# Rotary cross attention by pairs of heads, with each pair of queries turned twice, and products without use on TensorE around the stage

## The chip, the cores and the metric

The kernel runs on the 8 cores of one Trainium2 chip. Four sequences of 256 tokens are computed, each by two cores; the two cores of a sequence share nothing, and each owns one half of the tokens at the end. The metric is the device time of the slowest core, in microseconds, for one launch; a kernel's time is the median over its runs.

## The reference, cut to what matters

The program is a decoder of two layers: attention, cross attention and a feed-forward in the first, a Mamba-2 block, a cross attention with rotary positions and a mixture of experts behind an attention in the second. The change rewrites the rotary cross attention. With x (4, 256, 256) and a context of 256 x 128 for each sequence it is:

```
def apply_axial_rope(x, pos):                # 32 heads of 8, positions of 2 numbers in 0..1
    half = 2
    freqs = 10000.0 ** (-arange(half) / half)
    ang = pos[..., :, None] * freqs
    cos, sin = cos(ang)[:, :, None], sin(ang)[:, :, None]
    x1, x2 = pairs of neighbours of x
    return stack([x1 * cos - x2 * sin, x1 * sin + x2 * cos])

q = apply_axial_rope((layernorm(x) @ Wq).reshape(b, 256, 32, 8), pos)
k, v = split(ctx @ Wkv);  k = apply_axial_rope(k, pos)
w = softmax(einsum('bqhd,bkhd->bhqk', q, k) / sqrt(8))
x = x + einsum('bhqk,bkhd->bqhd', w, v) @ Wout + bout
```

## The kernel before

The stages follow one another: layer 0 (one stage), Mamba (`stage_mamba_1`), the rotary cross attention (`stage_cross_1`, which only calls `small_head_attention` with `rope=True`, L118), the attention (`stage_attention_1`), the experts (`stage_moe_1`). Between two of them `end_stage` (L56 to L61) makes all engines wait for one another. Inside a stage each engine has a list of instructions in the order of the code, and waits on semaphores; a wait holds everything behind it on that engine. The transfers that a stage starts with (`following.load`) are the weights of the stage after it.

**Head of the stage.** VectorE (DVE) makes the layer norm's moments, then the arguments of sine and cosine (L705 to L715), and only then the normalised x (L593). ScalarE (ACT) computes the sines (L545). TensorE (PE) projects the keys at once (L428), and turns the normalised x (L419) and projects the queries when it is there. The rotation (`take`, L633 to L637) is four instructions of VectorE. Products in bfloat16 would be too coarse, so every number of q and k is split in three bfloat16 parts: `high` on ACT (L528), `remainder` on DVE (L651), `middle` on ACT (L532), `low` on DVE (L656). The six places of the parts beside each other, with a first column that is kept for the row maximum, make 64 rows for a head; TensorE turns them, 8 heads at a time (`stack`, L440), and the turned stacks are copied to SBUF by DVE (keys, L678) and ACT (queries, L538). GpSimd (POOL) fills the constant places of these tiles (memsets, L323 to L330) while DVE works.

**Loop.** Units of 4 heads, each in two slots of 2 heads. Per slot: TensorE makes the scores (`scores`, L356) into one of two banks of PSUM, DVE takes the maxima (L604). The negated maxima of a unit are turned by TensorE (L410), copied by ACT (L516) and put by two DMAs of the SP queue (L300) into the first row of the query stacks. `LAG` = 4 units after the scores, TensorE makes them again, now shifted by the maximum and turned (L375), ACT takes the exponential (L503), TensorE sums the values (L392), and for each two units the result is copied (L509), turned back (L402) and divided (L611, L615).

**Tail.** The attended rows are turned (L419), copied (L521), projected (L428) and added to x (L685).

The attention stage begins with layer norm on DVE and POOL, the turn of the normalised x (L2390), its copy by ACT, and the projection of the keys (L2309) and queries (L2316). Its rotation is the three DVE instructions L2476 to L2479.

Of the kernel before, what the change touches and what calls it, by code (L numbers as in the profile page):

```python
# [12 lines left out]
P = 128  # L13
# [16 lines left out]
class Core:  # L30


    def __init__(self, nc, ctx):
# [6 lines left out]
        self.ident = self.sb("ident", [P, P])  # L40
        self.minus_half = self.sb("minus_half", [P, 64])
# [12 lines left out]
    def lasting(self, name):  # L54

        return self.nc.alloc_semaphore(name=name)  # L56

# [40 lines left out]
class RopeInputs:  # L98


    def __init__(self, core, ctx):
        sb = lambda n, s: core.sb("x1_" + n, s, F32, ctx)
        self.wq, self.wk, self.wv, self.wo = sb("wq", [P, KD, D]), sb("wk", [P, 1, D]), sb("wv", [P, 1, D]), sb("wo", [P, KD, D])
        self.bo, self.pos = sb("bo", [P, D]), sb("pos", [P, 2 * NT, 2])
        self.s_wq, self.s_wk, self.s_wv, self.s_late, self.s_pos = (
# [10 lines left out]


def small_head_attention(core, tag, nh, w, io, rope):  # L118

    nc, ps = core.nc, core.ps
    hd = D // nh
    PLACES = 6
    PITCH = 112 if hd == 16 else 64
    HG = P // PITCH
    KR = (1 + PLACES) * hd
    HV = 32  # L130
    UPB = nh // 4
    NU = B * UPB
    CU = 1 if rope else 2
    LAG = 4

    VU = 2 if rope else 1
    PB = 2 if hd == 16 else 1
    Q_AT = 6 if hd == 16 else 8
    V_AT = 14

    K_AT, NORM_AT, QUERY_AT = (0, 1, 2) if rope else (2, 0, 1)
    stack_at = lambda m, c: (Q_AT + 1 + 2 * c if m == 0 else Q_AT - 3 + c) if rope else Q_AT + 2 * c + m
    scale = float(hd) ** -0.5
    S_BANKS, T_BANKS, AV_BANK, TURN_BANK, RING_BANK = (0, 1), (2, 3), 4, 5 if rope else 4, 6
    base = lambda b: 2 * UPB * b - Q_AT - 2
    shut = lambda b: 2 * (UPB * (b + 1) - 1 + LAG + 3)
    FIRST, LAST = base(0), shut(B - 1) + 2


    rounds = {}  # L150
    for at in range(FIRST, LAST):
        for b in range(B):
            i = at - base(b)
            for kind, when in ((("norm", b), NORM_AT), (("q", b), QUERY_AT), (("k", b), K_AT), (("v", b), V_AT)):
# [12 lines left out]

    order = list(rounds)
    with ExitStack() as ctx:
        sb = lambda n, s, dt=F32: core.sb(tag + n, s, dt, ctx)  # L170
        sem = lambda n: core.sem(tag + n)
        KC = io["kv_blocks"]
        inputs = io["inputs"] if rope else None
        if rope:
            wq, wk, wv, wo, bo, pos, ctxT = inputs.wq, inputs.wk, inputs.wv, inputs.wo, inputs.bo, inputs.pos, io["ctxT"]
        else:
            wq, wk, wv, wo, bo = (sb(n, [P, k, D]) for n, k in (("wq", KD), ("wk", KC), ("wv", KC), ("wo", KD), ("bo", 1)))
            bo = bo[:, 0]
        ident16 = sb("ident16", [P, P], BF16)
        stats, mv, ve, rstd = core.stats, core.mv, core.ve, core.rstd  # L180
# [2739 lines left out]
```

## Time and profile before

| what | value |
|---|---|
| time, median of 3 runs | 378.68 us (377.69 to 378.73) |
| time of the profiled execution | 376.69 us |
| its span on the slowest core (core 3) | 374.9 us |
| spans of the 8 cores | 369.3 to 374.9 us |
| busy: PE, DVE, ACT, POOL | 301.4, 225.2, 182.3, 83.5 us |

The profile is that of core 3. Times inside it count from the first instruction of the span. The time of the execution is 1.8 us above the span of its slowest core, and 2.0 us below the median of the three runs. The granted clock of TensorE stands at 2.4 GHz (shown as 1.00) or at 1.2 GHz (0.50); a window between holds some of both. A busy TensorE is not a TensorE at its peak, since the ends of its products are modelled. From the timeline: the last projection of the Mamba stage begins at 158.87 and its last addition ends at 160.73, the rotary stage begins at 161.64 and ends with its addition at 235.07, and the attention stage begins at 236.0.

### The profile page before, as it was taken

The page shows a single profiled execution, that of the slowest core. Times are in us where ns is not written, and L with a number is a line of the kernel's source. Part 1 is how long each engine was busy: PE and PEld are TensorE (multiplying, and loading weights), DVE is VectorE, ACT ScalarE, POOL GpSimd, SP SyncE. Part 2 cuts the span into 40 slices and gives each one's busy share as a digit, 9 for nine tenths or more (in the row PEclk, how much of TensorE's full clock was granted, in tenths as well). Part 3 has the DMA queues.
Part 4 walks back from the last instruction along what each step waited for, and adds up shares of the span by engine and source line. Part 5 has one row for each costly group of instructions (what it writes and reads, how often), then busy time and mean ns, then how long its engine had stood idle before and what let it go on. Part 6 is the DMA issues. An engine that isn't in the chain of part 4 may idle for free. (4 is left out here: it accounts for less than half of the span.)

```text
span 374.9 us, 5308 instructions; the slowest of 8 cores (369.3 to 374.9 us)
## 1 busy us (share of the span) xinstructions
PE 301.4 (80%) x1857; PEld 222.2 (59%) x1857; DVE 225.2 (60%) x451; ACT 182.3 (49%) x371; POOL 83.5 (22%) x94
## 2 busy tenths in 40 slices
PE   2699899887499949825597987388999999499996
PEld 1475455656377747613342434274789998388885
DVE  2979967954237854486576701375775654488631
ACT  2446276254158863516234683012555665576641
POOL 2300000000104660061000000133376563114210
PEclk9989999999559987966556899686999999879999
DMA  7890000000210000059981000492000000299300
GB/s 203 235 335 7 8 2 6 0 2 0 60 41 0 0 2 2 0 144 249 327 305 49 2 2 0 126 319 108 0 3 2 1 2 0 73 323 328 120 0 14
DMA packets 14575, 31.85 MB, mean 85 GB/s; under 512 B 5158, under 2 KB 7766, under 8 KB 13526
## 3 DMA queue, kind: packets, MB, share of 16 engines
q1 hardware_dynamic: 14550, 31.52, 27.2%
q8 instruction: 15, 0.25, 0.3%
q14 instruction: 10, 0.08, 0.1%
HBM read 31.31 MB, written 0.18 MB: 84 GB/s over the span
## 5 line engine op out<-in xcount | busy, mean ns | idle before, releaser
L1062 PE MATMUL ps<-l_steps,l_ident 128*128 128x512 bf16 x135 | 33.5, 361 | 4.6 <-DVE l_steps L1495 2.9
L2418 ACT ACTIVATE a_prob<-ps,a_nmax 128x256 f32<-128x256 f32 x32 | 14.9, 471 | 24.2 <-DVE a_nmax L2484 24.2
L604 DVE TENSOR_REDUCE x_nmax<-ps 128x2 bf16<-128x512 f32 x32 | 20.6, 688 | 9.5 <-PE ps L356 9.5
L1495 DVE TENSOR_SCALAR l_steps<-l_scaled 128x1408 bf16<-128x1408 bf16 x45 | 22.7, 527 | 0.0
L1845 PE MATMUL ps<-m_ln_T,m_win 128*128 128x262 f32 x80 | 22.0, 425 | 0.0
L1062 PEld LDWEIGHTS ps<-l_steps,l_ident 128*128 128x128 bf16 x135 | 12.4, 97 | 15.0 <-DVE l_steps L1495 3.7
L503 ACT ACTIVATE x_probT<-ps 128x512 f32<-128x512 f32 x32 | 17.4, 595 | 6.6 <-PE ps L375 6.3
L2096 DVE SCALAR_TENSOR_TENSOR m_acc<-ps,m_conv_w,m_acc 128x256 f32<-128x256 f32 x40 | 17.7, 478 | 4.6 <-ACT m_acc L2002 4.2
L2500 DVE TENSOR_TENSOR a_probT_low<-ps,a_probT_high 128x512 fp32r<-128x512 f32 x16 | 11.1, 692 | 15.4 <-ACT a_probT_high L2445 15.2
L2281 POOL TENSOR_TENSOR a_prob<-a_prob,a_inv 128x512 f32<-128x512 f32 x16 | 17.2, 1074 | 10.0 <-DVE a_inv L2491 10.0
L1845 PEld LDWEIGHTS ps<-m_ln_T,m_win 128*128 128x128 f32 x80 | 16.5, 214 | 2.9
L356 PE MATMUL ps<-x_k_stacks,x_q_stacks 64*128 64x256 bf16 x64 | 12.7, 360 | 5.9 <-DVE x_nmax L604 4.1
L2635 POOL TENSOR_TENSOR e_gated<-e_gate,e_picked 128x512 f32<-128x512 f32 x8 | 10.2, 1272 | 29.4 <-ACT e_gate L2734 29.4
L2316 PEld LDWEIGHTS ps<-a_hT,a_wq 128*128 128x128 f32 x128 | 16.1, 203 | 0.8 <-issue 0.5
L2316 PE MATMUL ps<-a_hT,a_wq 128*128 128x128 f32 x128 | 16.5, 286 | 0.0
L2382 PE MATMUL ps<-a_wo,a_oT 128*128 128x256 f32 x64 | 16.2, 379 | 0.0
L956 POOL TENSOR_TENSOR row_rstd<-row_var,minus_half 128x2 f32<-128x2 f32 x3 | 2.3, 774 | 60.1 <-DVE row_var L1416 60.1
L2269 POOL CAST a_ident<-ident 128x128 bf16<-128x128 f32 x1 | 0.3, 289 | 65.4 <-POOLq L61 65.4
L2653 PE MATMUL ps<-e_weights_high,e_tT_high 128*128 128x512 f32 x32 | 14.4, 449 | 0.0
L2476 DVE TENSOR_TENSOR a_prod<-ps,a_wk_wv_rot 128x512 f32<-128x512 f32 x10 | 6.9, 690 | 12.2 <-PE ps L2316 6.5
L1797 POOL TENSOR_TENSOR m_conv<-m_acc 128x256 f32<-128x256 f32 x13 | 9.5, 729 | 20.7 <-DVE m_acc L2096 20.5
L2277 POOL TENSOR_TENSOR a_qT<-a_prod 128x512 f32<-128x512 f32 x8 | 10.7, 1343 | 13.7 <-DVE a_prod L2479 13.6
(370 smaller groups left out, 856.8 us busy)
## 6 DMA issues: line engine op xcount, KB each, us to landing
e_we<-in_experts SPq DMA_DIRECT2D x3, 1536.0 KB, 16.3
a_wq<-in_a_wq SPq DMA_DIRECT2D x8, 512.0 KB, 15.7
a_wo<-in_a_wo SPq DMA_DIRECT2D x8, 512.0 KB, 15.9
a_wq<-in_experts SPq DMA_DIRECT2D x2, 1536.0 KB, 11.7
a_wo<-in_experts SPq DMA_DIRECT2D x2, 1536.0 KB, 17.9
m_win<-in_m_winT SPq DMA_DIRECT2D x2, 1024.0 KB, 9.7
a_wk_wv_rot<-in_experts SPq DMA_DIRECT2D x1, 1536.0 KB, 23.7
l_w<-in_ffn_w SPq DMA_DIRECT2D x3, 352.0 KB, 6.8
```

The source lines that it names most:

```text
L356: mm = e.matmul(score_bank(n + i)[:, j * S:(j + 1) * S], stacks[0][r:r + PITCH, g, b * S + j * P:b * S + (j + 1) * P], stacks[1][r:r + PIT ...
L503: e.activation(probT[:, n % PT, :], shifted_bank(n), ACT.Exp).then_inc(s_ex, 1)
L604: e.tensor_reduce(nmax[:, c % 2, :, col], score_bank(n).rearrange("p (j k) -> p j k", j=2), AX.X, ALU.max, negate=True).then_inc(s_nm, 1)
L1062: mm = e.matmul(out, ident16[:], steps[:, n % RING, a:z], start=(k == 0), stop=False, skip_group_check=True)
L1495: e.tensor_scalar(steps[:, n % RING, :], scaled[:, m], NF4_FROM[k], side[1], side[0], ALU.mult)\
L1845: mm = e.matmul(bank_of(i)[kind], win[:, k, at:at + P], lnT[:, k], start=(k == 0), stop=(k == KD - 1))
L2096: ins = e.scalar_tensor_tensor(out, chan[:, :, HIST - back:WIDE - back], conv_w[:, c, TAPS - 1 - back:TAPS - back], part, ALU.mult, ALU.add)
L2281: e.tensor_tensor(prob[:, n % PR], prob[:, n % PR], inv[:, n % 2, :, None].to_broadcast([P, 2, S]), ALU.mult).then_inc(s_nrm, 1)
L2316: mm = e.matmul(bank_of(i)[:, j * P:(j + 1) * P], wq[:, k, h * P:(h + 1) * P], hT[:, k, OWN * P:T], start=(k == 0), stop=(k == KD - 1))
L2382: mm = e.matmul(ps[:, OUT, 0:D], oT[:, n % 2, j * P:(j + 1) * P], wo[:, 2 * n + j, :], start=(n == j == 0), stop=(n == NP - 1 and j == 1))
L2418: e.activation(prob[:, n % PR, j, :], heads(ps[:, SCORES[n % 2], :])[:, j, :], ACT.Exp, bias=nmax[:, n % 2, j:j + 1], accum_out=rsum[:, n ...
L2653: e.matmul(ps[:, bank, :], tH[:, k, :], of(wH, k), start=(k == 0), stop=False)
```

## The change

The two-fold function `small_head_attention` (L118 to L760) is gone; `stage_cross_1` is written anew.

- A step is a pair of heads. Both heads' parts lie beside each other, so that one turn of 128 x 128 makes 64 rows of each. The queries are turned first without the maximum (in groups of 4 pairs, `stack`), the scores are made, and DVE writes the negated maxima into the first column of the queries' parts; then the pair is turned a second time (`turn_with_maxima`) and ACT copies it over the first. The turn of the maxima, their copy and the 16 DMAs are gone.
- Scores have three banks of PSUM (0, 1, 5) where they had two. The shifted scores follow two steps behind the scores.
- The groups of values are of 4 heads where they were of 8. Queries are projected and split in two halves, so that the loop may begin with the first. The first half of the output projection is done inside the loop.
- The arguments, sines and cosines are made in the Mamba stage: 12 instructions on DVE right behind its layer norm, the sine on ACT (under the table that stands there for silu), one more on DVE.
- The memsets wait until the normalised x is made.
- `fill` multiplies the bfloat16 identity by itself, 512 columns, into a bank that nobody reads: 3 and 5 of them at the end of Mamba, 1, 3, 4, 4, 4 in the head of the rotary stage, 3, 2, 5 in its tail, 8 and 4 in the head of the attention stage, 46 in all.
- The bfloat16 identity lives in one place for all stages.

```
+    def fill(self, e, bank, n):
+        for _ in range(n):
+            e.matmul(self.ps[:, bank, :].rearrange("p (a c) -> p a c", c=P), self.ident16[:],
+                     self.ident16[:, None, :].to_broadcast([P, BANK // P, P]), start=True, stop=True)
...
             project(N - 2)
+            core.fill(e, SB, 3)
             project(N - 1)
+            core.fill(e, SB, 5)
...
+    SCORES, SHIFTED, AV, SMALL, TURN, K_BANK, V_BANK, Q_BANKS, OUT = (0, 1, 5), (2, 3), 4, 6, 7, 2, 3, (0, 4), (0, 1)
+    EXTRA = {0: ("stack", 0, 1), 1: ("stack", 1, 2), 2: ("stack", 1, 3), 3: ("stack", 0, 2), 4: ("stack", 0, 3)}
...
+            core.fill(e, 1, 4)
+            e.wait_ge(s_zero, 3)
+            stack(1, 0)
+            stack(1, 1)
+            core.fill(e, 1, 4)
+            stack(0, 0)
+            core.fill(e, 1, 4)
+            for i in range(LAST):
+                if i < NPAIR:
+                    scores(i)
+                if i == 1:
+                    stack(1, 2)
+                if 1 <= i <= NPAIR:
+                    turn_with_maxima(i - 1)
+                if 2 <= i < NPAIR + 2:
+                    shifted(i - 2)
+                if i in EXTRA and i != 1:
+                    stack(*EXTRA[i][1:])
+                if i >= 4 and i % 2 == 0:
+                    values(i // 2 - 2)
+                if i >= 5 and i % 2 == 1:
+                    turn_quad((i - 5) // 2)
+                if i == NPAIR - 3:
+                    turn_attended(0)
+                if i == NPAIR:
+                    project_out(0)
+            turn_quad(QUADS - 1)
+            core.fill(e, 5, 3)
+            turn_attended(1)
+            core.fill(e, 5, 2)
+            project_out(1)
+            core.fill(e, 5, 5)
...
+            for i in range(1, LAST):
+                if i <= NPAIR:
+                    copy_shifted(i - 1)
+                if i == 1:
+                    middle(0, 1)
+                if 5 <= i and i % 2 == 1:
+                    copy_group((i - 5) // 2)
+                if 2 <= i < NPAIR + 2:
+                    exps(i - 2)
...
+            core.fill(e, AV[0], 8)
             e.wait_ge(s_n, NT)
...
             mm.then_inc(s_tn, 1)
+            core.fill(e, AV[0], 4)
             e.wait_ge(s_hT, 1)
```

TensorE at the beginning of the loop, in the kernel before. `x_parts` are the split numbers, `x_k_stacks` and `x_q_stacks` the turned ones; the row that reads both of them with the keys first (L356) is the scores, with the queries first (L375) the shifted scores, and `x_nmax` are the maxima.

```order
L440 MATMUL ps<-x_ident,x_parts 128x128 x40
L356 MATMUL ps<-x_k_stacks,x_q_stacks 128x256 x8
L440 MATMUL ps<-x_ident,x_parts 128x128 x8
L356 MATMUL ps<-x_k_stacks,x_q_stacks 128x256 x4
L410 MATMUL ps<-x_ident,x_nmax 4x128 x2
L356 MATMUL ps<-x_k_stacks,x_q_stacks 128x256 x4
L440 MATMUL ps<-x_ident,x_parts 128x128 x8
L356 MATMUL ps<-x_k_stacks,x_q_stacks 128x256 x4
```

The same place now. L62 is `fill`, L1667 the first turn of the parts, L1689 the second with the maxima, L1679 the scores, L1701 the shifted scores.

```order
L62 MATMUL ps<-ident 128x512 x4
L1667 MATMUL ps<-ident,x_parts 128x128 x16
L62 MATMUL ps<-ident 128x512 x4
L1667 MATMUL ps<-ident,x_parts 128x128 x8
L62 MATMUL ps<-ident 128x512 x4
L1679 MATMUL ps<-x_k_stacks,x_q_stacks 128x256 x4
L1667 MATMUL ps<-ident,x_parts 128x128 x8
L1679 MATMUL ps<-x_k_stacks,x_q_stacks 128x256 x4
L1667 MATMUL ps<-ident,x_parts 128x128 x8
L1689 MATMUL ps<-ident,x_parts 128x128 x2
L1679 MATMUL ps<-x_k_stacks,x_q_stacks 128x256 x4
L1689 MATMUL ps<-ident,x_parts 128x128 x2
```

Ahead of the first scores stood 40 turns, and now 24 turns and 12 fills; the rest of the first turns went between the scores, and the second turns stand right behind the scores of the next pair.

DVE at the head of the rotary stage, before, from the sine's arguments to the first rotated keys:

```order
L715 TENSOR_SCALAR x_turns<-x_turns 128x64
L593 TENSOR_SCALAR x_ln_n<-x,row_moments,row_rstd 128x256 x2
L718 TENSOR_SCALAR x_trig_q<-x_trig 128x32
L633 TENSOR_TENSOR x_part<-ps,x_trig 128x512
L634 TENSOR_TENSOR x_part<-ps,x_trig 128x256
L635 TENSOR_TENSOR x_part<-ps,x_trig 128x256
L637 TENSOR_TENSOR x_raw<-x_part 128x512
```

And now (L1880 to L1884 are the rotation, L1933 takes the values, L1889 is `remainder`):

```order
L1882 TENSOR_TENSOR x_part<-ps,x_trig 128x128
L1884 TENSOR_TENSOR x_raw<-x_part 128x512
L1933 COPY x_v_b<-ps 128x64x8
L1889 TENSOR_TENSOR x_rest<-x_raw,x_parts 128x512
L1880 TENSOR_TENSOR x_part<-ps,x_trig_q 128x256
L1881 TENSOR_TENSOR x_part<-ps,x_trig_q 128x128
L1882 TENSOR_TENSOR x_part<-ps,x_trig_q 128x128
L1884 TENSOR_TENSOR x_raw<-x_part 128x256
```

The sine's arguments are gone from here, the values came up from the loop, and the queries are rotated in halves of 256 columns.

## Rows read from the trace of the kernel before

**Rows 1.** Windows of core 3: us; busy (count) per engine; granted clock; DMA share; GB/s
```profile
155.00:161.90 6.90, 4.54 (x20) 3.39 (x19) 2.20 (x5) 2.35 (x6) 0.00 (x0) 1.00 0.00 0
161.90:175.50 13.60, 6.54 (x16) 4.01 (x15) 10.56 (x27) 5.70 (x6) 7.07 (x8) 0.50 0.88 238
175.50:178.90 3.40, 1.05 (x16) 0.91 (x16) 2.42 (x6) 1.48 (x1) 0.00 (x0) 1.00 0.88 212
178.90:184.60 5.70, 2.92 (x24) 2.39 (x24) 3.45 (x6) 2.08 (x2) 0.00 (x0) 0.50 1.03 349
209.60:236.90 27.30, 19.69 (x204) 9.51 (x202) 8.64 (x25) 16.52 (x32) 0.29 (x1) 1.00 0.00 1
236.90:247.20 10.30, 6.73 (x22) 5.62 (x23) 3.15 (x9) 0.84 (x2) 1.36 (x2) 0.50 0.78 208
```

**Rows 2.** Timeline, Mamba's and the rotary stage's head: start, us, engine, line, operation [idle before]
```profile
105.55 0.17 DVE L2079 TENSOR_TENSOR m_dt_raw<-ps,m_bias_row 128x16 f32<-128x16 f32 x1 [3.91 <-PE ps L1927]
...
162.94 0.70 POOL L95 TENSOR_TENSOR row_rstd<-row_var,minus_half 128x2 f32<-128x2 f32 x1 [23.69 <-DVE row_var L85]
...
165.80 2.85 POOL L330 MEMSET x_v_b<- 128x3072 f32 x1
...
166.11 3.04 DVE L593 TENSOR_SCALAR x_ln_n<-x,row_moments,row_rstd 128x256 f32<-128x256 f32 x2
...
184.65 0.61 PE L356 MATMUL ps<-x_k_stacks,x_q_stacks 64*128 64x256 bf16 x4 [1.12 <-ACT x_q_stacks L538]
```

**Rows 3.** Groups by line and shape, 161 to 236: busy us, mean ns, idle before
```profile
L503 ACT ACTIVATE x_probT<-ps 128x512 f32<-128x512 f32 x32 | 17.4, 595 | 6.6 <-PE ps L375 6.3
...
L538 ACT ACTIVATE x_q_stacks<-ps 128x1024 bf16<-128x1024 bf16 x4 | 4.1, 1024 | 10.0 <-PE ps L440 10.0
...
L528 ACT ACTIVATE x_parts<-x_raw 128x1536 bf16<-128x1536 f32 x2 | 3.0, 1482 | 2.7 <-DVE x_raw L637 2.7
L516 ACT ACTIVATE x_nmaxT<-ps 4x256 bf16<-4x256 bf16 x8 | 2.9, 365 | 5.3 <-DMA x_q_stacks<-x_nmaxT 3.0 <-PE ps L410 2.1
...
L678 DVE COPY x_k_stacks<-ps 128x1024 bf16<-128x1024 bf16 x4 | 2.7, 685 | 0.5 <-PE ps L440 0.5
...
L532 ACT ACTIVATE x_parts<-x_rest 128x1024 bf16<-128x1024 f32 x2 | 2.1, 1056 | 1.5 <-DVE x_rest L651 1.5
```

**Rows 4.** Timeline, maxima and exponentials in the loop, and its last value sums
```profile
204.43 1.29 DVE L604 TENSOR_REDUCE x_nmax<-ps 128x2 bf16<-128x512 f32 x2 [0.49 <-PE ps L356]
204.86 1.09 ACT L503 ACTIVATE x_probT<-ps 128x512 f32<-128x512 f32 x2 [0.70 <-PE ps L375]
...
206.22 1.29 DVE L604 TENSOR_REDUCE x_nmax<-ps 128x2 bf16<-128x512 f32 x2 [0.49 <-PE ps L356]
...
209.25 1.29 DVE L604 TENSOR_REDUCE x_nmax<-ps 128x2 bf16<-128x512 f32 x2 [1.74 <-PE ps L356]
...
212.60 1.29 DVE L604 TENSOR_REDUCE x_nmax<-ps 128x2 bf16<-128x512 f32 x2 [0.38 <-PE ps L356]
...
227.75 1.07 PE L392 MATMUL ps<-x_probT,x_v_b 128*32 128x256 f32 x16 [0.17 <-ACT x_probT L503]
...
234.38 0.69 DVE L685 TENSOR_TENSOR x<-x,ps 128x512 f32<-128x512 f32 x1 [3.51 <-PE ps L428]
```

**Rows 5.** Timeline, head of the attention stage, and two instructions later in it
```profile
238.68 0.74 DVE L2505 TENSOR_SCALAR a_normed<-x,row_moments,row_rstd 128x256 f32<-128x256 f32 x2 [1.29 <-POOL row_rstd L95]
...
239.47 1.12 PE L2390 MATMUL ps<-ident,a_normed 128*128 128x128 f32 x4 [5.13 <-DVE a_normed L2505]
...
241.58 3.78 PE L2309 MATMUL ps<-a_hT,a_wk_wv_rot 128*128 128x256 f32 x8 [0.99 <-ACT a_hT L2431]
...
252.49 1.76 POOL L2277 TENSOR_TENSOR a_qT<-a_prod 128x512 f32<-128x512 f32 x1 [0.89 <-DVE a_prod L2479]
253.05 1.75 DVE L2261 TENSOR_TENSOR a_qT_low<-a_qT,a_qT_high 128x512 fp32r<-128x512 f32 x1
```

**Rows 6.** Page, costliest groups: products of 512 bfloat16 columns
```profile
L1062 PE MATMUL ps<-l_steps,l_ident 128*128 128x512 bf16 x135 | 33.5, 361 | 4.6 <-DVE l_steps L1495 2.9
```

More of the change, by code:

```diff
@@ L1676 @@
 TAPS = 4
+NHR = 32
+HDR = D // NHR
+ROWS = 64
+PER_HALF = NHR // 2
+NPAIR = NHR // 2
+QUADS = NHR // 4
 class MambaInputs:
@@ L1775, in stage_mamba_1 @@
         s_o, s_x, s_zero, s_chain = sem("projected"), sem("x_added"), sem("start_zeroed"), sem("tap_added")
+        whole, turns = sb("whole", [P, 2, 2 * NT, 8]), sb("turns", [P, 2, 2 * NT, 8])
+        s_rt = sem("rope_tables")
         block = ctx.enter_context(nc.Block())
@@ L2011, in _ @@
                     e.activation(aH[:], a_dt[:], ACT.Copy).then_inc(s_dtv, 1)
+                if c == 2:
+                    e.wait_ge(s_rt, 5)
+                    e.activation(following.trig[:], turns[:], ACT.Sin).then_inc(s_rt, 1)
                 if c >= 3 and c % 2:
@@ L2067, in _ @@
                                 ALU.subtract, ALU.mult).then_inc(s_n, 1)
+            e.wait_ge(following.s_pos, 16)
+            arg = turns[:].rearrange("p n t (c i m) -> p n t c i m", c=2, i=2)
+            for i in range(2):
+                for m in range(2):
+                    f = ROPE_BASE ** (-i / 2)
+                    e.tensor_scalar(arg[:, 0, :, :, i, m], following.pos[:], f, PI / 2, ALU.mult, ALU.add)
+                    ins = e.tensor_scalar(arg[:, 1, :, :, i, m], following.pos[:], (2 * m - 1) * f, None, ALU.mult)
+            ins.then_inc(s_rt, 1)
+            e.wait_ge(s_rt, 1)
+            e.tensor_scalar(whole[:], turns[:], 1 / (2 * PI), ROUND, ALU.mult, ALU.add).then_inc(s_rt, 1)
+            e.wait_ge(s_rt, 2)
+            e.tensor_scalar(whole[:], whole[:], ROUND, -2 * PI, ALU.subtract, ALU.mult).then_inc(s_rt, 1)
+            e.wait_ge(s_rt, 3)
+            e.tensor_tensor(turns[:], turns[:], whole[:], ALU.add).then_inc(s_rt, 1)
+            e.wait_ge(s_rt, 4)
+            e.tensor_scalar(turns[:], turns[:], SIN_END, -SIN_END, ALU.min, ALU.max).then_inc(s_rt, 1)
             e.wait_ge(s_small, 80)
@@ L2108, in _ @@
                                     a_row[:, None, :].to_broadcast([P, NT, NHM]), ALU.mult).then_inc(s_dtv, 1)
+                if c == 4:
+                    e.wait_ge(s_rt, 6)
+                    e.tensor_scalar(following.trig_q[:], following.trig[:, :, 0:NT, :], HDR ** -0.5, None, ALU.mult).then_inc(s_rt, 1)
                 if SCALE_AT <= c < SCALE_AT + XT:
@@ L2227, in stage_attention_1 @@
         s_wq, s_wo = inputs.s_wq, inputs.s_wo
-        s_id, s_n, s_res, s_tn, s_hT = (sem(n) for n in ("ident16_set", "normed", "residual_normed", "h_turned", "hT_ready"))
+        s_n, s_res, s_tn, s_hT = (sem(n) for n in ("normed", "residual_normed", "h_turned", "hT_ready"))
         s_v, s_vH, s_vL = sem("v_made"), sem("v_high"), sem("v_low")
@@ L2805 @@
 ROUTER_STEPS = 8
-def stage_cross_1(core, d, inputs, ctxT, following):
-    io = {"kv_blocks": 1, "inputs": inputs, "ctxT": ctxT, "dram": d, "following": following}
-    small_head_attention(core, "x1_", 32, None, io, rope=True)
 def decoder_kernel(nc, dram):
```

925 lines of the change are left out of this document (331 added, 594 removed).

## The prediction

> **What bounds the kernel now.** I read the windows first. They show that the granted clock of TensorE is not one number: around the rotary stage it stands at half from 161.9 to 175.5, at full to 178.9, at half again, and at full from 209.6 on; in the attention stage it is at half from 236.9 to 247.2 [rows 1]. In none of these windows is an engine busy all the time, so the stage is bound by a chain that goes back and forth. The timeline shows the chain, in three parts. **Head**, 161.64 to 184.65, when the first scores begin [rows 2]: layer norm, rotation, four steps of splitting, turns and copies, each on another engine. The normalisation L593 took 3.04 for two instructions, beside GpSimd's memset of 2.85 [rows 2]; in the attention stage the same pair of instructions needs 0.74 [rows 5]. **Loop**, 184.65 to 228.82, the end of the last value sums (227.75 + 1.07) [rows 4]. The maxima of two heads take 1.29, but at half clock a new pair comes only every 206.22 - 204.43 = 1.79, and the pair beside which the value sums stand takes 209.25 - 206.22 = 3.03. At full clock a unit of four heads takes 212.60 - 209.25 = 3.35 [rows 4]. **Tail**, 228.82 to 235.07 (234.38 + 0.69) [rows 4], one thing after another.
>
> **The change: the head.** Normalised x: moments and variances as before, the power on GpSimd ends at 163.64 [rows 2], then two instructions undisturbed, since the memsets wait for them: 164.4. Before it was 169.15, so 4.75 are gone; this is the sine's arguments (moved to Mamba) and the memsets together. From here I add, for DVE and ACT, by columns: 512 columns on DVE 0.69 (the last row of [rows 4]), the first and second copies of 1536 and 1024 columns on ACT 1.48 and 1.06, the copies of a turned stack 0.69 on DVE and 1.02 on ACT [rows 3]; a handover costs about 0.05.
> Rotated keys 164.45 + 2.25 = 166.7; `high` 168.23; `remainder` 168.96; `middle` 170.06. Rotation of the first half of the queries, 1.2: 170.2. `low` of the keys: 170.9. `high`, `remainder`, `middle`, `low` of half the queries, with the copy of the first key stack between: 172.6. Turn of the first query stack to 173.4, its copy to 174.5, and the first scores: 10.1 earlier than 184.65. The query projection is no longer on this chain, since `remainder` and `middle` of the keys last longer than it.
> Two things push that back. The bias additions of GpSimd (two, 1.4 together) now come right behind the memsets, about 168.1 to 169.5, when DVE wants `remainder`, an instruction with both inputs in SBUF. The pair L2277 and L2261 shows what then happens: 1.76 and 1.75 in each other's company [rows 5], where DVE needs 0.69 for this size [rows 4]. I take 0.6, bounds 0 and 1.3. By the Trainium skill (SBUF — State Buffer, Who interferes with whom) a DVE instruction with two SBUF inputs waits for a GpSimd instruction that reads SBUF, and not for one that only writes, while tensor_scalar may hold the shared pair in its fast mode. By that, the trace agrees on L593, and the memsets cost the rotation nothing, and only the bias addition counts.
> The other is the clock. TensorE has nothing from the end of the fill behind the query projection (about 168.7) to the first turn of the keys (170.9 to 171.5). In the trace the clock fell at 161.9, when TensorE had done nothing from 160.0 to 161.68, and at 178.9, after a stretch in which it was busy 1.05 of 3.40 [rows 1]. I expect a fall on some of the eight cores, and the slowest counts. Then 24 turns and 8 fills stand ahead of the scores at half speed. A fill at full clock costs about 33.5 / 135 = 0.25 [rows 6], at half twice that: 4 fills are 1.7 to 2.0 and no longer hide under the 1.02 copy. The first scores then begin 2.5 later. Head: -10.1 + 0.6 + 2.5 = **-7.0**, bounds -10.1 and -5.5.
> From 178.90 to 184.60 TensorE made turns alone, busy 2.92 of 5.70, and the clock stayed at half [rows 1]. The Trainium skill (TensorE: Matmul & The Clock Gate, Part 4: PE-mode transpose) says that transposes do not count as activity in the same way; by that, the turns of the head and the second turns could not bring the clock back, and only the fills and scores would. The sum would be that of the rival of the half clock below.
>
> **The loop.** 16 steps of a pair. ACT: copy of the turned pair, 256 columns, 0.37 [rows 3], two exponentials 1.09 [rows 4], and every second step the copy of a group of 256 columns, 0.35. The shifted scores of the next pair need both banks empty, that is the last exponential; their latency of 0.4 lies under the copy. So a step is 1.5, and with the group copy 1.8: 3.3 to 3.4 for four heads, about the 3.35 that the trace has at full clock. The loop gains nothing per head there; it gains where the clock was at half, in the two banks, and in the lag (four units before, of which the last run without maxima). The first six steps carry the rest of the stacks as well: DVE 6 x 1.29 of maxima, 2 x 0.69 of key stacks and 0.9 of splitting; ACT 4 exponential pairs, 5 pair copies, 3 query stacks of 1.02, a group and 1.4 of splitting, 11. Followed step by step they end 12.8 after the first scores. Then 10 steps of 1.7 and the first half of the attended rows 0.35: 17.4. Two steps without scores and the last sums: 4.3. Together 34.5; with 1.0 for steps that run at half clock at the beginning, 35.5. Before: 228.82 - 184.65 = 44.2. **-8.7**, bounds -11 and -5. The 16 DMAs are off SP's queue; nothing else was queued behind them there, since the weights' transfers were issued ahead.
> **The tail.** Groups of 256 columns instead of 512 and half of the attended rows already projected: copy 0.4, turn 0.4, division 0.45, turn 0.4, copy 0.4, projection 0.95, addition 0.7 with handovers 4.1, where it was 6.25. The 3 fills (0.75) stand against 0.45 of division and cost 0.15; the last 5 (1.1 to 1.25) end after the addition and hold the barrier for perhaps 0.3. **-1.8**, bounds -2.2 and -0.5.
> **The attention stage.** 8 fills take 2.0 at full clock and 4.0 at half, against 3.4 from the stage's beginning to the turn L2390. With the clock kept, L2390 falls from 1.12 to 0.63 and L2309 from 3.78 to 1.9 [rows 5]; both are on the chain to the keys. **-2.4**; if the clock is at half there, +0.6. What comes behind is DVE's rotation, the same as before.
> **Mamba.** 12 small instructions of DVE, under 2 together, in the 3.91 that it waits for the first projection [rows 2], one more later, and a small sine on ACT: nothing. 3 fills (0.75) lie where TensorE waits for the last normalised block, about as long: +0.1; the last 5 end at about 161.2 against the addition's 160.73: +0.3.
> Sum: -7.0 - 8.7 - 1.8 - 2.4 + 0.4 = **-19.5**. Against the profiled execution: 376.69 - 19.5 = 357.2. The median of the runs lies 2.0 higher, so **359.2**.
>
> **The rivals.** *The clock is kept through the head.* The gap of 2.4 has 8 fills around it. Then -2.5 and -1.0 more: 355.7. Against it: eight cores, and one is enough. *The clock stays at half through the loop and after*, as it was in the trace through the first scores. Then a unit takes 1.79 + 3.03 = 4.8 instead of 3.35 [rows 4]; over six units 8.7, and 3.0 in the attention stage: 359.2 + 11.7 = 370.9. For it: turns may not count; against it: from 209.60 to 236.90 TensorE was busy 19.69 of 27.30 with the same kinds of products, and it stayed at full [rows 1], and fills stand in the head. *The steps do not overlap*, the case that ends slower. The order of TensorE is fixed, and a second turn waits for the maxima with the shifted scores, values and turns of a group queued behind it; the lag is two pairs where it was four units. If each step went through scores 0.5, maxima 1.29, turn 0.2, copy 0.37, shifted scores 0.5 and exponentials 1.09 alone, it would take 3.95, and 18 steps 71 instead of 35.5: 394.7. It decides at 3.1 per step, where the loop eats the 19.5. Against it: TensorE has scores of the pair ahead in a third bank before it waits, so maxima and exponentials run beside each other. That the change does not do what it says: the fills might be too few to move the clock anywhere; that is the half-clock rival.
>
> **How the numbers follow.** Forecast with its own spread (355.7 excluded) 0.70; clock kept in the head 0.12; half clock in the loop, in full or in part, 0.12; slower 0.03; a loop whose step comes out at 2.0 to 2.5 for reasons not seen here 0.03. The range takes in the kept clock with the loop at its better bound (355.7 - 2.3 = 353.4) and about half of the half-clock case (365). A measurement of this kernel can tell about 0.3% from no change, 1.1 us; nothing of the forecast lies there. Faster 0.96, same 0.01, slower 0.03.
>
> **What would show it.** The first scores 13 to 17 after the stage's beginning; if they come later than 18, the splitting chain was misjudged. `remainder` of the keys longer than 0.8: the bias addition; if it is 0.69, that step is wrong. The clock in the head: if it is full from Mamba to the loop on all cores, the 2.5 are wrong. Two steps of the loop at full clock: 3.3 to 3.6; ACT should have hardly any idle time there. From the last value sums to the addition 4.1. L2309's successor 1.9 and not 3.8. The prediction is wrong as a whole if the second turns are waited for by the whole queue of TensorE for a microsecond or more in each step.

## The result and the profile after

The changed kernel takes 358.43 us (median of four runs, 355.85 to 359.34), against 378.19 for the kernel before in the same session; the ratio is 0.9466, with a 95% interval of 0.94 to 0.9533. The profiled execution took 355.85, with a span of 354.0 on core 2: 20.9 less span than the 374.9 of before. Forecast were 359.2, in a range of 353.4 to 365.0. In several executions, the kernel before included, the cores of one or both dies ran a long stretch outside the rotary stage at a lower granted clock (core 3 of e1 shows 0.81 where core 1 shows 1.00), which adds 10 to 15 us; the ratios leave such executions out, the medians don't, and the experiments are read by stretch and by core.

Where the difference lies, from the beginnings and ends of rows in the two timelines:

| stretch | before | after | difference | forecast |
|---|---|---|---|---|
| start of the span to the first product of the rotary keys | 161.68 | 160.69 | -1.0 | +0.4 |
| head: from there to the first scores | 22.97 | 14.55 | -8.4 | -7.0 |
| loop: to the end of the last value sums | 44.17 | 35.99 | -8.2 | -8.7 |
| tail: to the end of the addition | 6.25 | 4.33 | -1.9 | -1.8 |
| from there to the end of the span | 139.83 | 138.44 | -1.4 | -2.4 |
| sum | 374.9 | 354.0 | -20.9 | -19.5 |

The windows of core 2 (us; busy and count for PE, weight load, DVE, ACT, POOL; granted clock; DMA share; GB/s) answer to [rows 1]:

```profile
160.69:168.24 7.55, 6.37 (x36) 4.36 (x36) 5.72 (x17) 3.37 (x4) 5.47 (x7) 1.00 0.67 206
168.24:170.12 1.88, 0.00 (x0) 0.03 (x1) 1.71 (x5) 1.75 (x2) 0.51 (x1) 1.00 0.90 254
170.12:173.49 3.37, 3.37 (x20) 2.27 (x21) 2.74 (x7) 0.74 (x2) 0.00 (x0) 0.50 1.02 305
173.49:175.24 1.75, 1.50 (x13) 0.77 (x12) 0.46 (x2) 1.08 (x2) 0.00 (x0) 0.99 0.92 217
175.24:211.23 35.99, 30.84 (x348) 14.19 (x348) 24.72 (x50) 28.48 (x61) 0.00 (x0) 1.00 0.56 185
211.23:216.78 5.55, 4.14 (x18) 1.99 (x18) 1.12 (x3) 0.77 (x2) 0.00 (x0) 1.00 0.00 0
```

In the rotary stage, half clock is left in one stretch of 3.4, behind a window in which TensorE did nothing at all. The whole loop and the tail stand at full clock. Core 5 shows the head without the fall:

```profile
165.13:167.01 1.88, 0.00 (x0) 0.03 (x1) 1.70 (x5) 1.75 (x2) 0.50 (x1) 1.00 1.03 296
167.01:168.84 1.83, 1.83 (x20) 1.22 (x21) 1.61 (x4) 0.74 (x2) 0.00 (x0) 1.00 0.98 288
```

The same 16 turns and 4 fills take 1.83 here and 3.37 on core 2. The head is 12.99 on core 5 and 14.38 to 14.57 on the other seven, so the fall costs up to 1.55. Most of that is the fills themselves: the four behind the first 16 turns take 1.03 on core 5 and 1.90 at half clock, and the turn of the query stack stands behind them; e3, without them, puts the fall alone at 0.4.

The head of core 2 in the timeline, against [rows 2]: the normalised x L1928 takes 0.73 where it took 3.04, `remainder` of the keys L1889 takes 1.02 beside the bias additions L1657. The first three rows are of the kernel before (core 3): two of the instructions that make the sine's arguments, L711 and L715, stood beside the memsets as well (L715 beside L330 of [rows 2]) and ended with them. In the Mamba stage of the changed kernel the same two, L1453 and L1457, take 0.20 each.

```profile
163.72 1.98 DVE L711 TENSOR_SCALAR x_whole<-x_whole 128x64 f32<-128x64 f32 x1
164.70 0.95 POOL L325 MEMSET x_parts<- 128x1024 bf16 x1
166.00 2.71 DVE L715 TENSOR_SCALAR x_turns<-x_turns 128x64 f32<-128x64 f32 x1
102.17 0.20 DVE L1453 TENSOR_SCALAR m_whole<-m_whole 128x64 f32<-128x64 f32 x1
160.69 1.10 PE L1748 MATMUL ps<-x_wk,x_ctxT 128*128 128x256 f32 x4 [0.92 <-PEq L68]
162.68 0.73 DVE L1928 TENSOR_SCALAR x_ln_n<-x,row_moments,row_rstd 128x256 f32<-128x256 f32 x2 [0.81 <-POOL row_rstd L1647]
166.89 1.86 POOL L1657 TENSOR_TENSOR x<-x,x_bo 128x256 f32<-128x256 f32 x2
167.14 1.02 DVE L1889 TENSOR_TENSOR x_rest<-x_raw,x_parts 128x512 f32<-128x512 f32 x1 [0.95 <-ACT x_parts L1809]
170.12 1.87 PE L1667 MATMUL ps<-ident,x_parts 128*128 128x128 bf16 x16 [2.34 <-DVE x_parts L1894]
175.24 0.39 PE L1679 MATMUL ps<-x_k_stacks,x_q_stacks 64*128 64x256 bf16 x4 [0.25 <-ACT x_q_stacks L1818]
```

The loop, a unit of four heads at full clock, in the timeline and, in the last row, as a window; it answers to [rows 4]. L1907 are the maxima, L1689 the second turn, L1701 the shifted scores, L1716 the value sums, L1724 the turn of a group:

```profile
189.10 1.29 DVE L1907 TENSOR_REDUCE x_parts<-ps 128x2 bf16<-128x512 f32 x2 [0.27 <-PE ps L1679]
189.60 0.38 ACT L1835 ACTIVATE x_attG<-ps 128x256 f32<-128x256 f32 x1
190.03 0.44 PE L1724 MATMUL ps<-ident,x_attG 128*128 128x128 f32 x2 [0.42 <-ACT x_attG L1835]
190.40 0.39 PE L1679 MATMUL ps<-x_k_stacks,x_q_stacks 64*128 64x256 bf16 x4
190.72 0.28 PE L1689 MATMUL ps<-ident,x_parts 128*128 128x128 bf16 x2
190.83 1.30 DVE L1907 TENSOR_REDUCE x_parts<-ps 128x2 bf16<-128x512 f32 x2 [0.43 <-PE ps L1679]
190.94 0.46 PE L1701 MATMUL ps<-x_q_stacks,x_k_stacks 64*128 64x256 bf16 x4
191.33 1.07 PE L1716 MATMUL ps<-x_probT,x_v_b 128*32 128x256 f32 x16
192.33 0.39 PE L1679 MATMUL ps<-x_k_stacks,x_q_stacks 64*128 64x256 bf16 x4
192.76 1.29 DVE L1907 TENSOR_REDUCE x_parts<-ps 128x2 bf16<-128x512 f32 x2 [0.27 <-PE ps L1679]
189.10:192.76 3.66, 3.24 (x40) 1.36 (x39) 2.92 (x6) 3.04 (x7) 0.00 (x0) 1.00 0.98 335
```

The period is 192.76 - 189.10 = 3.66, and not 3.3 to 3.4; the old loop at full clock took 3.35. TensorE is busy 3.24 of it, ScalarE 3.04 and VectorE 2.92. TensorE goes from one thing to the next with a single wait, 0.42 for the copied group; DVE waits in both steps, and the scores that it waits for stand behind the turn of a group in one step and behind the value sums in the other. Later in the loop `project_out(0)`, 1.13 at 207.53, stands ahead of the last shifted scores, and the exponentials behind them waited 0.97:

```profile
207.53 1.13 PE L1740 MATMUL ps<-x_wo,x_ln_nT 128*128 128x256 f32 x4
208.59 0.39 PE L1701 MATMUL ps<-x_q_stacks,x_k_stacks 64*128 64x256 bf16 x4
209.02 1.08 ACT L1829 ACTIVATE x_probT<-ps 128x512 f32<-128x512 f32 x2 [0.97 <-PE ps L1701]
210.16 1.07 PE L1716 MATMUL ps<-x_probT,x_v_b 128*32 128x256 f32 x16 [0.80 <-ACT x_probT L1829]
214.67 1.24 PE L62 MATMUL ps<-ident 128*128 128x512 bf16 x5
214.87 0.69 DVE L1959 TENSOR_TENSOR x<-x,ps 128x512 f32<-128x512 f32 x1 [2.20 <-PE ps L1740]
216.83 1.89 PE L62 MATMUL ps<-ident 128*128 128x512 bf16 x8 [0.91 <-PEq L68]
220.27 0.66 PE L2195 MATMUL ps<-ident,a_normed 128*128 128x128 f32 x4 [1.56 <-DVE a_normed L2311]
221.92 1.99 PE L2114 MATMUL ps<-a_hT,a_wk_wv_rot 128*128 128x256 f32 x8
```

The last rows are the seam and the head of the attention stage, against [rows 5]: L2195 0.66 for 1.12 and L2114 1.99 for 3.78. From 215.56, the end of the addition, to 216.83 are 1.27, where 0.93 stood (235.07 to 236.0).

### The profile page after: what moved, and what is told of

Same layout as the page of the kernel before. It is cut to its first block and busy times, and to the rows that moved or that the text cites. A ratio compares the mean times of both kernels' runs of the same rounds, so it can differ in the third digit from the quotient of the medians.

```text
span 354.0 us, 5464 instructions; the slowest of 8 cores (350.5 to 354.0 us)
## 1 busy us (share of the span) xinstructions
PE 297.2 (84%) x1920; PEld 219.6 (62%) x1927; DVE 222.4 (63%) x464; ACT 183.5 (52%) x385; POOL 82.0 (23%) x91
## 5 line engine op out<-in xcount | busy, mean ns | idle before, releaser
L425 PE MATMUL ps<-l_steps,ident 128*128 128x512 bf16 (+1 forms) x128 | 32.1, 360 | 6.2 <-DVE l_steps L858 3.9
L1907 DVE TENSOR_REDUCE x_parts<-ps 128x2 bf16<-128x512 f32 x32 | 20.6, 691 | 7.6 <-PE ps L1679 7.6
L425 PEld LDWEIGHTS ps<-l_steps,ident 128*128 128x128 bf16 x135 | 12.5, 97 | 15.9 <-DVE l_steps L858 3.2
L319 POOL TENSOR_TENSOR row_rstd<-row_var,minus_half 128x2 f32<-128x2 f32 x3 | 2.3, 776 | 57.7 <-DVE row_var L779 57.7
L2121 PE MATMUL ps<-a_hT,a_wq 128*128 128x128 f32 x128 | 15.5, 276 | 0.0
L2121 PEld LDWEIGHTS ps<-a_hT,a_wq 128*128 128x128 f32 x128 | 15.0, 192 | 0.7 <-issue 0.5
L102 POOL TENSOR_TENSOR row_rstd<-row_var,minus_half 128x2 f32<-128x2 f32 x3 | 2.1, 695 | 50.5 <-DVE row_var L92 50.5
L62 PE MATMUL ps<-ident 128*128 128x512 bf16 x46 | 12.8, 401 | 0.9 <-PEq L68 0.9
L1370 ACT ACTIVATE m_acc<-ps,m_conv_b,m_conv_w 128x256 f32<-128x256 f32 x20 | 11.5, 574 | 3.4 <-PE ps L1215 3.4
```

The source lines that it names most:

```text
L425: mm = e.matmul(out, ident16[:], steps[:, n % RING, a:z], start=(k == 0), stop=False, skip_group_check=True)
L1907: e.tensor_reduce(parts[:, 0, f, :, at, 0], ps[:, SCORES[n % len(SCORES)], :].rearrange("p (j k) -> p j k", j=2), AX.X, ALU.max, negate=Tr ...
L2121: mm = e.matmul(bank_of(i)[:, j * P:(j + 1) * P], wq[:, k, h * P:(h + 1) * P], hT[:, k, OWN * P:T], start=(k == 0), stop=(k == KD - 1))
```

## The experiments

The table has, for the profiled execution of each kernel, the range over the eight cores (an outlier apart), worked out like the table above. "Seam" is from the rotary addition to the first keys' product L2114; the last column is the median over the cores from the first rotary product to the end of the span, left out where the long stretch at a lower clock lay behind the stage. That column holds the later stages too, and they differ from one execution to the next: it is 191.3 for the changed kernel here and 193.3 in its execution of the section before. So a difference of less than 2 in it shows nothing by itself. Of e2 six cores are in the table; the other two are told below.

| kernel | head | loop | tail | seam | to the end |
|---|---|---|---|---|---|
| before | 22.95 to 22.97 | 43.91 to 44.17 | 6.25 | 6.51 | 212.9 |
| changed (e9) | 13.27 to 14.57 | 35.94 (one 36.60) | 4.33 | 6.35 | 191.3 |
| e1, no fill | 13.38 to 13.78 | 36.40 to 36.47 | 4.33 to 5.54 | 6.48 | 193.0 |
| e2, before with fills | 23.94 to 24.86 | 43.53 to 45.26 | 6.25 | 6.38 | 212.3 |
| e3, no fill in the head | 13.12 to 13.77 | 36.40 to 36.47 | 4.34 | 6.35 | 190.9 |
| e4, no fill in attention | 12.98 to 14.59 | 35.94 | 4.34 | 6.35 to 6.82 | 192.7 |
| e5, memsets early | 15.56 to 15.75 | 35.94 | 4.34 | 6.36 | |
| e6, two banks | 14.28 to 14.57 | 36.33 | 4.34 | 6.36 | |
| e7, bias late | 13.94 to 14.18 | 35.94 (one 36.60) | 4.34 | 6.35 | |
| e8, twelve fills | 12.98 to 12.99 | 35.94 | 4.34 | 6.35 | |
| e10, scores ahead | 14.25 to 14.55 | 35.41 | 4.33 | 6.35 | 191.3 |
| e11, three edits | 12.65 | 35.41 | 4.33 | 6.35 | 188.2 |
| e12, and no last fills | 12.66 to 13.07 | 35.41 | 4.33 | 6.02 | 189.3 |

**e1: no fill anywhere**, all twelve places and 46 products taken out.

```
-            core.fill(e, SB, 3)
...
-            core.fill(e, SB, 5)
...
-            core.fill(e, 1, 1)
...
-            core.fill(e, AV[0], 8)
```

> The changed kernel without any of its 46 fills. Theory (the fills carry the clock from the rotary head into the loop): the loop begins at half clock as it did in the kernel before, where a unit of four heads took 1.79 + 3.03 = 4.8 instead of the 3.66 that the changed kernel shows; over six units 7, the head of the attention stage 2.3 more (L2309 3.78 instead of 1.9), the two barriers 0.6 less: 358.4 + 8.7 = 367. Rival (scores and second turns bring the clock back by themselves within a few steps): only the attention head and at most two units, 359 to 362.

Six runs, median 367.42; this is the theory's 367 by accident, since its two slowest cores reach the rotary stage only at 168.56 and 170.55, where the other six do at 157.5 to 161.1. The stage itself speaks against the theory. Windows of core 1, in which the loop begins at 170.99:

```profile
168.00:170.99 2.99, 1.25 (x11) 0.78 (x9) 2.47 (x7) 1.34 (x3) 0.00 (x0) 0.50 1.01 236
170.99:175.00 4.01, 4.01 (x34) 2.29 (x36) 3.37 (x6) 2.38 (x4) 0.00 (x0) 0.55 0.96 307
175.00:207.46 32.46, 27.64 (x317) 12.37 (x316) 21.45 (x45) 25.99 (x58) 0.00 (x0) 1.00 0.50 160
207.46:213.00 5.54, 3.18 (x9) 1.66 (x8) 1.12 (x3) 0.77 (x2) 0.00 (x0) 0.62 0.00 0
```

The loop starts at half clock and is at full four us later, by its own scores and turns; it loses 0.5, not 7. What the fills do carry is the tail: without them it is 5.5 on three of the cores, 4.94 on two and 4.34 on three. The rival holds for the stage, and the rewrite alone is worth 212.9 - 193.0 = 19.9, nearly all of the gain. The 46 fills are worth 1.7 by the table, which is within the spread of that column; no execution of e1 was free of late cores, so the total doesn't tell either.

**e2: the kernel before with the 46 fills** at the corresponding places.

```
                         turn(b, "norm", (s_n, 2 * b + 2))
+                        core.fill(e, 2, 3)
...
                         project(b, "q", wq, KD, of_norm)
+                        core.fill(e, 2, 4)
...
+                                if i in (stack_at(1, 3), stack_at(0, 0)):
+                                    core.fill(e, 2, 4)
```

> The kernel before with the same 46 fills at the same seams and nothing else of the change. Theory (the clock is worth as much as the rewrite): the loop stands at full clock from its beginning, some five of its units at 3.35 instead of 4.8 make -7, the attention head -2.3, the barriers +0.6: 378.2 - 8.7 = 369.5. Rival (the gaps of the old head are too long for the same fills, and the gain is the rewrite's alone): the loop stays at half to about 25 us after the first scores, only the attention head gains, 376 to 377.

Windows of core 3, whose loop begins at 183.78:

```profile
183.78:189.00 5.22, 2.85 (x25) 1.25 (x26) 3.87 (x6) 1.40 (x2) 0.00 (x0) 1.00 0.98 294
189.00:207.80 18.80, 16.79 (x103) 7.00 (x101) 12.31 (x20) 7.62 (x14) 0.00 (x0) 0.50 0.25 92
207.80:228.85 21.05, 18.50 (x190) 7.61 (x186) 6.80 (x17) 15.33 (x30) 0.00 (x0) 0.88 0.00 1
```

The fills do bring the old loop to its start at full clock, and it falls all the same 5 us later and stays at half for 18.8: the loop is 45.1 on this core, longer than without fills, and the head 1.0 to 1.9 longer, since fills stand on its chain. To the end the median of the six cores is 0.6 less. The two cores left out of the table, 4 and 5, reached the stage late, at 170.4 and 172.8, and gained more: head 22.4, loop 43.3, 207.9 to the end, 5 less than before; their loops too were at full clock when they began and at half from 3 us on. The theory that the clock was worth as much as the rewrite falls, on these two cores as well. The half clock of the old loop did not come from the state in which it was entered. That it came from its sparse first units is read from rows: TensorE was busy 2.85 of the 5.22 ahead of the fall, where in the new loop it is busy 4.66 of the first 5.22.

**e3: the sixteen fills of the rotary head taken out**, the others kept (the lines `core.fill(e, 1, ...)` of the head).

> The changed kernel without the 16 fills of the rotary head; the ten of Mamba's end and of the tail's seam and the twelve of the attention head stay. Theory: the loop pays for it as without any fill, 7 less the 0.9 by which the fills at half clock were on the chain to the query stack: 364 to 365. Rival: the scores bring the clock back within one or two steps, and the head is shorter by the fills: 357.5 to 359.5.

The head is 1.1 shorter than with fills at half clock, the loop 0.5 longer, the tail 4.34. The rival holds in size as well: net -0.6 on the cores where the clock falls. As they are placed, the sixteen cost a little. On a core that keeps the clock (12.99) they gain 0.4 of head and 0.5 of loop. To the end it is 190.9 against 191.3, too close to tell.

**e4: the twelve fills of the attention head taken out.**

```
-            core.fill(e, AV[0], 8)
             e.wait_ge(s_n, NT)
...
-            core.fill(e, AV[0], 4)
```

> The changed kernel without the 8 and 4 fills of the attention head. Theory: TensorE has nothing for 3.4 there, the clock falls, L2195 takes 1.1 instead of 0.66 and L2114 3.8 instead of 1.99, both on the chain to the keys: 358.4 + 2.3 = 360.7. Rival: the rotation of DVE behind them is late anyway for another reason, and the time stays at 358.4.

```profile
218.15 1.11 PE L2194 MATMUL ps<-ident,a_normed 128*128 128x128 f32 x4 [4.35 <-DVE a_normed L2309]
220.25 3.74 PE L2114 MATMUL ps<-a_hT,a_wk_wv_rot 128*128 128x256 f32 x8 [0.99 <-ACT a_hT L2235]
```

The timeline of core 4 shows both durations of before again. On five cores the seam alone is 0.46 longer, so with L2114 up to 2.2 is lost by the end of the keys' products, as expected. To the end it is 192.7 against 191.3; how much of the loss arrives there is within the spread of that column and stays open.

**e5: the memsets right behind the power**, as before.

```
-            e.wait_ge(s_n, NT)
             flat = parts[:].rearrange("p m f j h r -> p (m f j h) r")
...
+            e.wait_ge(s_n, NT)
             e.wait_ge(inputs.s_late, 32)
```

> The changed kernel with GpSimd's memsets right behind the power, as in the kernel before, and only the bias additions waiting for the normalised x. Theory (the normalised x shares something with the memsets): its two instructions take 3.0 again instead of 0.73, the head becomes 2.3 longer less what it gives back since the bias additions no longer meet the remainder of the keys (0.33): 14.5 becomes 16.5. Rival (the memsets were harmless and the old 3.04 came from something else): the head stays within 0.4 of 14.5.

```profile
159.96 0.95 POOL L1649 MEMSET x_parts<- 128x1024 bf16 x1
160.05 3.81 DVE L1928 TENSOR_SCALAR x_ln_n<-x,row_moments,row_rstd 128x256 f32<-128x256 f32 x2 [0.81 <-POOL row_rstd L1647]
161.83 1.57 POOL L1653 MEMSET x_v_b<- 128x1536 f32 x1
```

On core 6 the normalisation takes 3.81 and ends 0.5 after the last memset. In the head of 15.74 the turns stand at full clock (170.00 to 173.80 at 1.00), so its neighbour is the 12.99 of core 5: +2.75, which is 3.08 for the wait less the 0.33 of `remainder`, 0.69 again. The theory holds, somewhat above its size. The Trainium skill (SBUF — State Buffer, Who interferes with whom) says that tensor_scalar can run in a mode that takes the ports which DVE shares with GpSimd, and that then whoever issues second blocks in full. The trace agrees: 0.73 without, 3.81 with memsets beside it, which only write. The rotation took 2.26 beside the same memsets (163.33 to 165.59 in the changed kernel) and 2.26 behind them in e5 (163.78 to 166.04).

**e6: two banks for the scores.**

```
-    SCORES, ... = (0, 1, 5), ...
+    SCORES, ... = (0, 1), ...
```

> The changed kernel with two banks for the scores instead of three. Theory A (the third bank makes maxima and exponentials overlap, as the prediction argued against the slower case): without it a step is scores 0.45 and maxima 1.29 one after the other beside a chain of turn, copy and shifted scores, some 2.1 per step, and the loop 36 becomes 40 to 43. Theory B (TensorE's list and not the bank sets the period): the period of four heads stays at 3.66 to 3.75 and the loop at 36 to 37.

The loop is 36.33 on all cores, 0.4 longer, and the period stays: on core 4 the maxima begin at 181.63, 183.36 and 185.30, so 3.67 for four heads. Theory B. The third bank is not what makes the steps overlap.

**e7: the bias additions held until 16 maxima are done.**

```
             e.wait_ge(inputs.s_late, 32)
+            e.wait_ge(s_nm, 16)
```

> The changed kernel with GpSimd's two bias additions held until 16 maxima are done. Theory (they meet the remainder of the keys on VectorE): that instruction falls from 1.02 to 0.69, and the head from 14.5 to 14.2 (or from 13.0 to 12.65 on a core that keeps the clock); some of it may come back on the maxima in the loop. Rival (1.02 is the price of its shape, with its second input in bfloat16): no change.

```profile
166.82 0.69 DVE L1890 TENSOR_TENSOR x_rest<-x_raw,x_parts 128x512 f32<-128x512 f32 x1 [0.95 <-ACT x_parts L1810]
```

0.69 on core 3, as the theory has it, and the head is some 0.4 shorter. The loop stays at 35.94; the one 36.60 is a loop with a stretch at lower clock (core 7, 0.87 from 171 to 180), as e9 has one too.

**e8: twelve fills behind the query projection instead of four.**

```
-            core.fill(e, 1, 4)
+            core.fill(e, 1, 12)
             e.wait_ge(s_zero, 3)
```

> The changed kernel with 12 fills instead of 4 behind the query projection, 2.1 more at full clock in the 2.34 that TensorE waits for the low parts of the keys. Theory (the gap is what the clock falls in): all cores keep the full clock through the head, and each shows the 13.0 that one core of the changed kernel shows, against 14.4 to 14.6 of the other seven. Rival (the fall has another cause, or the fills end after the keys are there): 14.5 or more.

```profile
165.73:167.61 1.88, 1.27 (x6) 0.41 (x5) 1.71 (x5) 1.75 (x2) 0.51 (x1) 1.00 1.00 343
167.61:171.17 3.56, 3.30 (x32) 1.97 (x33) 3.22 (x8) 1.81 (x4) 0.00 (x0) 1.00 1.02 281
```

All eight cores show 12.98 or 12.99, and full clock (windows of core 0). With TensorE busy in the gap the clock does not fall: shown. Against no fill in the head (e3, 13.4) this is 0.4.

**e9 to e12, on one chip, against the kernel before there.** e9 is the changed kernel again; e10 moves the scores:

```
+            scores(0)
             for i in range(LAST):
-                if i < NPAIR:
-                    scores(i)
...
                     stack(*EXTRA[i][1:])
+                if i + 1 < NPAIR:
+                    scores(i + 1)
                 if i >= 4 and i % 2 == 0:
                     values(i // 2 - 2)
```

> The changed kernel again, as the neighbour of the next three. Every theory here expects the head at 14.4 to 14.6 (13.0 on a core that keeps the clock), the loop at 35.95, the tail at 4.33, and a ratio to the kernel before of 0.94 to 0.953.

> The changed kernel with each pair's scores moved in TensorE's list from ahead of the second turn of the pair before it to behind that step's shifted scores, ahead of values and of the turn of a group. Theory (the period of 3.66 comes from TensorE's list: 1.07 of value sums stand between shifted scores and the next scores, and VectorE idles 0.43 and 0.27 per step for them): the period falls to ScalarE's sum of 3.3 to 3.4, six to seven units, the loop 36 becomes 34.0 to 34.5, the time 1.5 to 2 less. Rival (ScalarE's turned pair now comes later, as the second turn stands behind the value sums): the loop stays within 0.4 of 36 or gets longer.

| kernel | ratio to before | 95% interval | median of its runs |
|---|---|---|---|
| e9, changed | 0.9519 | 0.9448 to 0.9589 | 362.48 |
| e10, scores ahead | 0.9446 | 0.9403 to 0.9489 | 355.43 |
| e11, three edits | 0.9353 | 0.9326 to 0.9380 | 351.05 |
| e12, and without the last fills | 0.9369 | 0.9319 to 0.9419 | 352.92 |

The intervals of e9 and e10 overlap, so the ratios alone don't tell these two apart; those of e9 and e11 don't overlap. The timeline of e10, core 2:

```profile
190.75 1.07 PE L1716 MATMUL ps<-x_probT,x_v_b 128*32 128x256 f32 x16
190.76 1.29 DVE L1908 TENSOR_REDUCE x_parts<-ps 128x2 bf16<-128x512 f32 x2
191.76 0.29 PE L1689 MATMUL ps<-ident,x_parts 128*128 128x128 bf16 x2
192.08 0.38 ACT L1823 ACTIVATE x_q_stacks<-ps 128x256 bf16<-128x256 bf16 x1 [0.45 <-PE ps L1689]
192.62 1.30 DVE L1908 TENSOR_REDUCE x_parts<-ps 128x2 bf16<-128x512 f32 x2 [0.57 <-PE ps L1679]
```

Half a success. The scores are there when DVE has done the pair before (190.76 has no wait), but now the second turn L1689 stands behind the value sums and ACT waits 0.45 for it. The period is 192.62 - 189.06 = 3.56 (the maxima before these begin at 189.06) instead of 3.66, and the loop 35.41: 0.5 of the 1.5 to 2 that were expected. A wait was moved from one engine to another.

e11 has scores ahead, twelve fills and late bias additions; e12 in addition lacks `core.fill(e, SB, 5)` at the end of Mamba and `core.fill(e, 5, 5)` at the end of the tail.

> Scores ahead, twelve fills behind the query projection instead of four, and the bias additions after 16 maxima, together. Theory: the head is 14.5 - 1.55 - 0.33 = 12.65, the loop 34.2, together 3.6 less than the changed kernel: a ratio to it of 0.990. Rival: the loop keeps its 36 and only the 1.9 of the head come out, 0.995.

> As the one before, and without the last five fills of Mamba and the last five of the rotary tail. Theory: each barrier opens 0.3 earlier (the gap from one stage's addition to the next stage 0.96 instead of 1.27), 0.6 less; the heads behind keep the clock through their own fills. Rival: these ten fills carry the clock over the barriers, and without them the projection of the values or the turn of the attention head runs at half, which gives back 0.5 to 2.

e11 shows the head that the parts add up to, 12.65 on every core, with a loop of 35.41, and its six runs (350.46 to 351.36) lie below every run of both kernels: it beats both. It gains more than head and loop explain (188.2 to the end against 191.3, of which they give 2.2): in the attention stage four of its cores keep the full clock behind the keys, where the other four, like core 2 of the changed kernel, are at half for a while: from 6 to 36 us behind the rotary addition the granted clock is 1.00 on the four and 0.89 or 0.94 on the others. Why just there was not tried and stays open. e12 gets the 0.33 at the seam, and on four cores gives 0.4 back in the head: the first products of core 0 run at half clock, 1.66 where it was 1.10.

```profile
159.95 0.69 DVE L1545 TENSOR_TENSOR x<-x,ps 128x512 f32<-128x512 f32 x1 [1.22 <-PE ps L1287]
161.59 1.66 PE L1748 MATMUL ps<-x_wk,x_ctxT 128*128 128x256 f32 x4 [1.68 <-PEq L68]
```

The five fills at a barrier are thus paid with 0.33, and Mamba's five return about as much on half of the cores. Behind the tail's barrier e12 shows 0.89 in the same 30 us on all eight cores, where four of e11's had 1.00, and to the end it is 189.3 against 188.2, although its seam is 0.33 shorter. One execution of each doesn't show that the five fills of the tail are the cause. Both of e12's theories hold in part, and it is not faster than e11.

## Why the prediction was right, and where its steps were not

- **Head, -7.0 put, -8.4 measured.** The chain was the one described. Without the clock's fall it is 12.99 (core 5 and e8) where the ideal and the 0.6 of the bias gave 13.5. Two terms were mis-sized: the fall 1.55 instead of 2.5, as 4 fills and 16 turns at half took 3.37 for 1.83 and the clock was back when the query stack's turn began (of the 24 turns and 8 fills counted at half, 8 and 4 ran at full); and the bias addition 0.33 (1.02 for 0.69, gone in e7) instead of 0.6. The 4.75 of the normalised x came out to the hundredth (161.68 to 169.15 before, 160.69 to 163.41 after), and mostly from the memsets: undisturbed, L711 and L715 need 0.20 each and L593 0.73, so in the kernel before the end of the normalisation would come some 4.0 earlier without them. This is an estimate from these rows, 1.8 at L711 and 2.2 at the overlapping L715 and L593. The sine's arguments by themselves are the small rest. In the changed kernel, where only the normalisation stands beside the memsets, they would cost 2.75 to 3.08 (e5).
- **The clock falls on some cores.** On seven of eight, in the gap named; e8 shows the cause. The rival in which it is kept holds on core 5 alone.
- **Loop, -8.7 put, -8.2 measured, by errors that cancel, which is luck.** "3.3 to 3.4 for four heads", from ACT's sum, failed: 3.66, since TensorE's list (value sums between shifted scores and scores, turn of a group behind a copy) sets the period; e10, which changes that list and nothing else, moves it, though only to 3.56. ACT was not without idle time, it was busy 28.5 of 36.0. By the maxima of core 2 (the sixth pair's end at 186.74, the last pair's at 205.59), the first six steps took 11.5 and not 12.8 + 1.0, for the loop began at full clock and needed no 1.0; the ten steps behind them took 18.85 and not 17.4; and the end took 5.6 and not 4.3, as the half projection `project_out(0)` stood ahead of the last shifted scores. The argument against the slower rival named the third bank; e6 takes that reason away (0.4), and what is left as the reason is the order with a lag of two pairs, which no run tried. Nor did a run take the parts of the loop's rewrite one by one (order and lag, the turned maxima and their 16 DMAs, the smaller groups), so how the 8.2 divide among them stays open. What rows show is that the period at full clock got longer, 3.66 for 3.35, and that the old loop stood at half clock for most of its first 25 us.
- **Rival of the half clock through the loop** (370.9, 0.12): its condition was entered on purpose in e1, and the loop left it in 4 us. It deserved less, and the fills deserved less of the credit.
- **Tail, -1.8 put, -1.9 measured.** Right; without fills it is longer on five of eight cores, by 0.6 to 1.2 (e1).
- **Attention head, -2.4 put.** L2195 and L2114 fell as put; from the stage's beginning to the end of the keys' products 9.33 became 7.08, and from the rotary addition to the first instruction of VectorE in the experts' stage 88.95 became 86.35 (324.02 - 235.07 and 301.91 - 215.56), 2.6 less with the 0.33 of the barrier included. To the end of the span only 1.4 remain, since the experts' stage was 1.2 longer on core 2 than on core 3 of before (52.1 for 50.9), with a stretch of 0.82 to 0.89 in its granted clock.
- **Mamba, +0.4 put, -1.0 measured.** The barrier's 0.3 is there (0.95 before, 1.27 now, from the addition to the first product of the stage). But the stage begins at 157.2 to 161.7 on the cores of before and at 157.6 to 160.7 after, so a difference of 1.0 between two single cores says nothing.

The Trainium skill (TensorE: Matmul & The Clock Gate, Part 4: PE-mode transpose) says that transposes do not count as TensorE's activity in the same way as products. The windows of e1 are the nearest rows: turns alone at 0.50, and full clock once scores stood between the turns. That goes with the rule and does not prove it; in the changed kernel the clock came back at 173.49 behind 16 turns and 4 fills.

## What to carry to other kernels

Read the order of the slowest list before you add up the busiest engine: here the engines were busy 2.92 to 3.24 of a period of 3.66, because products without haste stood ahead of those that another engine waited for. Products without use paid here in the one gap in which the clock falls, and in a tail of single steps; the others of the head only lengthened its chain where they ran at half clock, and ahead of the sparse old loop they did not last. Take memsets of GpSimd away from beside tensor_scalar instructions on VectorE, small ones too.

## What was not expected of the hardware

- A loop entered at full clock fell to half after 5 us and stayed there for 18.8 (e2), and one entered at half was at full after 4 us (e1): in these two it was the loop that decided, not the state at its door.
- Memsets from 159.96 to 163.40 stretched two 256-column instructions from 0.73 to 3.81 (e5), and in the kernel before two of 64 columns from 0.20 to 1.98 and 2.71.
- Five fills of 1.24 hold a barrier by 0.33 and, at Mamba's end, save 0.4 on half of the cores (e12).
